# Router logits by expert, shared units moved between the marks, GpSimd's additions behind the norm

### What is the reference?

```python
xn = layernorm(x)
static = xn @ W.T;  k = q = rmsnorm(xn per head) * k_norm_w
# per step: S = lam*S; S += beta * k (x) (v - k^T S); o = q^T S,  v = -static
attn = layernorm(static + o) * o_norm_w + o_norm_b
logits = xn @ router_w.T                       # 8 experts
topk_p, topk_i = top_k(softmax(logits), 2)
for e in range(8):
    moe += square(relu(xn @ w_fc[e].T)) @ w_proj[e].T * combine[:, e]
moe += square(relu(xn @ shared_fc.T)) @ shared_proj.T
out = x + attn + moe
```

### What does the change do?

Logits: the router's weights become the stationary operand (padded with zeros to 32 columns), four column tiles of TensorE take four tiles of 512 tokens at a time, ScalarE copies the result, and TensorE transposes it back to tokens. The bank of the logits is now one of the units' banks, so unit 1 waits for the maximum. Shared units 8 to 15 stand behind the eight groups of `find`; 20 shared units are ahead of the slots in place of 16, and the state pass may start at beat 17 in place of 20. VectorE makes owners, weights and halves between the marks, and the first key products before the names. GpSimd's additions to xs wait for the whole norm. The slots have three xT buffers in place of two.

```diff
-XG, NY, NW = 6, 4, 3
+XG, NX, NY, NW = 6, 3, 4, 3
+LW = 32
+LT = P // LW
-FIRST, SHARED = 12, 16
-PASS_FROM = 20
+FIRST, SHARED = 16, 20
+PASS_FROM = 17
...
+        logT = [hr[1], hs[1]]
-        psS = [bank(n) for n in (3, 4, 3, 7, 4, 0, 1, 4)]
-        pslog = bank(4)[:, 0:NT * E]
+        psS = [bank(n) for n in (3, 4, 3, 7, 3, 0, 1, 4)]
+        pslogT = [bank(2), bank(4)]
+        pslog = flat(ps[1][:, 2:4, :]).rearrange("p (i x) -> p i x", x=LW)[:, :, 0:E]
...
 # GpSimd
             pool.wait_ge(onb_in, 16)
+            pool.wait_ge(xn_made, NG)
+            pool.wait_ge(xna_made, NG)
             for n in range(NG):
-                pool.wait_ge(xn_made, n + 1)
-                pool.wait_ge(xna_made, n + 1)
...
 # ScalarE
             out_of_ps(5)
+            def logits_out(n):
+                act.wait_ge(logT_ps, n + 1)
+                a.copy(logT[n], pslogT[n]).then_inc(logT_made, 1)
+            logits_out(0)
             squares(1)
             out_of_ps(7)
+            logits_out(1)
...
-            for g in range(NT // 4):
-                keys(g)
-            for n in range(9, FIRST + 1):
-                unit(n)
+            for n in range(OHN):
+                if n < OHN // 2:
+                    keys(2 * n)
+                    keys(2 * n + 1)
+                unit(9 + n)
...
 # VectorE: owners(), weights(), halves() hold the lines that stood behind the marks
+            for n in range(OHN):
+                mark(n)
+                if n == 1:
+                    owners()
+                elif n == 2:
+                    weights()
+                elif n == 3:
+                    halves()
+                elif n == 5:
+                    update_keys()
+                    shared_in_xs(2)
             key_products(0)
+            dve.wait_ge(mark_ps, OHN)
+            c.up(v.tensor_scalar(spare, psname[:, 0:SLOTS], 0.5, None, ALU.is_lt))
...
                 if tile_ends(at):
                     norm_a(at // 2 - 1)
-                i = tile_of(n - 1 if n is not None else UNITS - 1 if j == UNITS - FIRST else None)
-                if i is not None and i % 4 == 3:
-                    shared_in_xs(i // 4)
                 solve(lo, mid)
                 norm_before(at)
                 if h is not None:
                     mask_state(h)
                 norm_behind(at)
+                i = tile_of(n - 1 if n is not None else UNITS - 1 if j == UNITS - FIRST else None)
+                if i is not None and i % 4 == 3:
+                    shared_in_xs(i // 4)
                 solve(mid, hi)
...
 # TensorE
-            def logits(g):
-                wait_xnT(pe, g)
-                for i in range(4 * g, 4 * g + 4):
-                    ins = mm(pslog[:, E * i:E * i + E], xnT[:, i, :], rw_sb[:, :], start=True, stop=True)
-                if g == NT // 4 - 1:
+            def logits(n):
+                for g in range(4 * n, 4 * n + 4):
+                    wait_xnT(pe, g)
+                if n == 0:
+                    pe.wait_ge(rw_in, 16)
+                tiles_ = xnT[:, NT // 2 * n:NT // 2 * (n + 1), :].rearrange("p (q c) t -> p c q t", c=LT)
+                for c_ in range(LT):
+                    ins = mm(pslogT[n][c_ * LW:(c_ + 1) * LW, :], rw_sb[:, :], tiles_[:, c_], start=True, stop=True)
+                ins.then_inc(logT_ps, 1)
+            def logits_by_token(n):
+                pe.wait_ge(logT_made, n + 1)
+                to = ps[1][:, 2 + n, :]
+                for q in range(NT // 2 // LT):
+                    ins = tr(to[:, P * q:P * q + P], logT[n][:, P * q:P * q + P], ident[:, :])
+                if n:
                     ins.then_inc(logits_ps, 1)
...
-                if g == 0:
-                    pe.wait_ge(rw_in, 16)
-                else:
-                    logits(g - 1)
-            logits(NT // 4 - 1)
+                if g == 5:
+                    logits(0)
+            logits_by_token(0)
+            logits(1)
...
             up(0)
+            logits_by_token(1)
+            pe.wait_ge(max_made, 1)
             for i in range(2):
                 shared(i)
...
-            for n in range(4):
+            for n in range(OHN // 2):
                 keys(2 * n)
                 keys(2 * n + 1)
                 find(n)
-            for n in range(4, OHN):
+                shared(8 + n)
+            for n in range(OHN // 2, OHN):
                 find(n)
-                if n == 5:
-                    shared(8)
+                shared(8 + n)
             pe.wait_ge(headsum_made, 1)
             gram(0)
-            for i in range(9, FIRST):
-                shared(i)
...
-                mm(psU[i % 2], GS[i % 2], ident[:, :], start=True, stop=False, skip_group_check=True).then_inc(g_ps, 1)
+                tr(psU[i % 2], GS[i % 2], ident[:, :]).then_inc(g_ps, 1)
...
                 if n == SHARED - 1:
                     pe.wait_ge(xs_shared, 2)
-                    for k in range(2):
+                    for k in range(NX):
```

More of the change, by code:

```diff
@@ L223, in build @@
         w_sb = sb("w_sb", [P, D])
-        rw_sb = sb("rw_sb", [P, E])
+        rw_sb = sb("rw_sb", [P, LW])
         knw_sb = sb("knw_sb", [P, 1])
@@ L265, in build @@
         yb1 = sb("yb1", [P, 4, D])
-        slot_sb = sb("slot_sb", [P, XG + 2 + NY, D])
+        slot_sb = sb("slot_sb", [P, XG + NX + NY, D])
         xg = [slot_sb[:, i, :] for i in range(XG)]
-        xT = [slot_sb[:, XG + i, :] for i in range(2)]
-        ys = [slot_sb[:, XG + 2 + i, :] for i in range(NY)]
+        xT = [slot_sb[:, XG + i, :] for i in range(NX)]
+        ys = [slot_sb[:, XG + NX + i, :] for i in range(NY)]
         sh = sb("sh", [P, 4, FF])
         hr, hs = [sh[:, n, :] for n in range(2)], [sh[:, 2 + n, :] for n in range(2)]
+        logT = [hr[1], hs[1]]
         def flat(ap):
@@ L397, in build @@
         ksq_made, fac_ps, fac_read = sem("ksq_made"), sem("fac_ps"), sem("fac_read")
+        rw_zero, logT_ps, logT_made = sem("rw_zero"), sem("logT_ps"), sem("logT_made")
         logits_ps, max_made, exp_made, both_made = sem("logits_ps"), sem("max_made"), sem("exp_made"), sem("both_made")
@@ L462, in _ @@
                     load_x(sp, n, b)
-            sp.dma_start(rw_sb[:, :], rwT).then_inc(rw_in, 16)
+            sp.wait_ge(rw_zero, 1)
+            sp.dma_start(rw_sb[:, 0:E], rwT).then_inc(rw_in, 16)
             sp.dma_start(sfc_sb[:, :], sfcT).then_inc(shared_in, 16)
@@ L509, in _ @@
             g = nc.gpsimd
+            g.memset(rw_sb[:, :], 0.0).then_inc(rw_zero, 1)
             m = Count(masks_made)
@@ L583, in fetch @@
                 if t >= XG:
-                    if t - XG < 2:
+                    if t - XG < NX:
                         pool.wait_ge(xT_ps, t - XG + 1)
                     else:
-                        pool.wait_ge(y_ps, t - XG - 1)
+                        pool.wait_ge(y_ps, t - XG - NX + 1)
                 g.indirect_dma_start(out=xg[t % XG], out_offset=None, in_=table,
@@ L711, in keys @@
                              scale=knw_sb[:, 0:1]).then_inc(kT_made, 1)
-            for g in range(NT // 4):
-                keys(g)
-            for n in range(9, FIRST + 1):
-                unit(n)
+            for n in range(OHN):
[3 more added lines that the diff above has]
+                unit(9 + n)
             def to_T(t):
-                a.copy(xT[t % 2], psX).then_inc(xT_made, 1)
+                a.copy(xT[t % NX], psX).then_inc(xT_made, 1)
             def key_squares(n):
@@ L819, in _ @@
                     act.wait_ge(y_ps, t + 1)
-                    if t + 2 < SLOTS:
-                        to_T(t + 2)
+                    if t + NX < SLOTS:
+                        to_T(t + NX)
                     if t >= NY:
@@ L909, in _ @@
             dve.wait_ge(logits_ps, 1)
-            lg = by_e(pslog)
+            lg = pslog
             link(v.tensor_reduce(st[:, 0, :], lg, AX.X, ALU.max))
@@ L1012, in update_keys @@
                                 ALU.mult).then_inc(kw_made, 1)
-            for n in range(OHN):
-                mark(n)
-                if n == 5:
[L1017 to L1042, removed]
@@ L1045, in _ @@
[L1045 to L1056, removed]
             def key_products(g):
@@ L1075, in key_products, with owners @@
                 ins.then_inc(kp_made, 1)
-            key_products(0)
+            def owners():
+                link(v.tensor_tensor(past, slot_no.unsqueeze(2).to_broadcast([P, SLOTS, E]),
+                                     tiles[:, 1:2, :].to_broadcast([P, SLOTS, E]), ALU.is_ge))
+                link(v.tensor_reduce(owner_f, past, AX.X, ALU.add))
+                link(v.tensor_scalar(owner_f, owner_f, float(E - 1), None, ALU.min))
+                v.tensor_copy(owner[:, :], owner_f).then_inc(owner_made, 1)
@@ new lines, in weights @@
+            def weights():
+                dve.wait_ge(exp_made, 1)
+                link(v.tensor_reduce(st[:, 2, :], ex, AX.X, ALU.add))
+                link(v.reciprocal(wgt[:, 0, :], st[:, 2, :]))
```

(41 more changed lines are left out.)

### What does the profiler show before the change?

The page is one execution under the profiler, slowest core; times in us unless marked ns, Lnnn a source line. Parts: engine busy times, 40 slices in busy tenths (PEclk is TensorE's granted clock), DMA queues, the critical chain, the costliest instruction groups (busy, mean ns, idle before and its releaser), DMA issues.

```text
span 474.3 us, 10180 instructions
## 1 busy us (share of the span) xinstructions
PE 399.0 (84%) x3244; PEld 305.3 (64%) x3244; DVE 359.6 (76%) x731; ACT 314.1 (66%) x840; POOL 184.0 (39%) x199
## 2 busy tenths in 40 slices
PE   0599989698999898989888899788999887787883
PEld 0599777476877675666466666465666555566672
DVE  5958966929898997888896999696889842333993
ACT  2446963135576566777677887757877878888771
POOL 5422300050337765455355555446555442210000
PEclk9999985579899999999999999999999999999997
DMA  8320000160233433322223233323233333029114
GB/s 223 112 82 0 2 0 1 48 229 7 83 96 107 125 104 101 102 88 93 78 80 100 87 98 98 93 64 101 80 87 109 94 102 88 20 88 281 32 37 112
DMA packets 37827, 41.90 MB, mean 88 GB/s; under 512 B 5168, under 2 KB 26032, under 8 KB 37648
## 3 DMA queue, kind: packets, MB, share of 16 engines
q1 hardware_dynamic: 28752, 29.83, 21.4%
q0 software_dynamic: 4544, 9.32, 6.5%
q10 hardware_dynamic: 4480, 2.10, 1.8%
HBM read 32.38 MB, written 8.85 MB: 87 GB/s over the span
## 4 chain that ended last, share of the span: by engine, by line
PE 47%; ACT 20%; DVE 19%; issue 10%; DMA 1%; ACTq 0%; DVEq 0%
PE ps L1292 15%; PE ps L1387 7%; ACT xn L761 7%; DVE tmp L1100 5%; PE ps L1328 4%; ACT sh L671 4%; PE ps L1315 4%; PE ps L1375 3%; PE ps L1257 3%; DVE tmp L1119 3%; DVE xs L1199 3%; PE ps L1446 2%; PE ps L1432 2%; ACT ps L750 2%; ACT slot_sb L719 2%
## 5 line engine op out<-in xcount | busy, mean ns | idle before, releaser
L595 POOL DMA_INDIRECT slot_y<-slot_sb,dest_of x71 | 80.9, 1139 | 131.3 <-ACT slot_sb L824 125.4
L665 ACT ACTIVATE sh<-ps 128x512 f32<-128x512 f32 x103 | 61.3, 595 | 102.5 <-PE ps L1292 102.5
L589 POOL DMA_INDIRECT slot_sb<-table,row_of x71 | 79.1, 1114 | 76.6 <-DVE row_of L1053 43.2
L1292 PE MATMUL ps<-slot_sb,wst 128*128 128x128 f32 x568 | 80.9, 285 | 12.8 <-ACT slot_sb L719 11.5
L1141 DVE TENSOR_TENSOR R<-ps,same 128x512 f32<-128x512 f32 x64 | 44.0, 687 | 56.3 <-PE ps L1446 56.2
L1292 PEld LDWEIGHTS ps<-slot_sb,wst 128*128 128x128 f32 x568 | 69.1, 192 | 25.6 <-ACT slot_sb L719 23.5
L1100 DVE TENSOR_TENSOR tmp<-ps,GY 128x1024 f32<-128x1024 f32 (+3 forms) x88 | 74.8, 876 | 10.5 <-PE ps L1387 9.5
L1328 PE MATMUL ps<-pj_sb,sh 128*128 x568 | 75.3, 276 | 0.0
L1387 PE MATMUL ps<-xn,headsum 128*128 128x512 f32 (+7 forms) x160 | 64.3, 510 | 10.9 <-DVE tmp L1100 5.9
L1328 PEld LDWEIGHTS ps<-pj_sb,sh 128*128 128x128 f32 x568 | 71.9, 197 | 0.4 <-issue 0.4
L761 ACT COPY xn<-ps 32x128 f32<-32x128 f32 x256 | 65.4, 255 | 4.9 <-PE ps L1432 2.3
(11 more groups left out here) (166 smaller groups left out, 518.7 us busy)
## 6 DMA issues: line engine op xcount, KB each, us to landing
wst<-fcT SPq DMA_DIRECT2D x71, 256.0 KB
table<-xn SPq DMA_DIRECT2D x4, 512.0 KB, 3.2
pj_sb<-pjT SPq DMA_DIRECT2D x1, 2048.0 KB, 11.0
KT<-slot_y SPq DMA_DIRECT2D x8, 256.0 KB, 4.7
tmp<-slot_y SPq DMA_DIRECT2D x8, 256.0 KB, 5.1
slot_sb<-table,row_of POOLq DMA_INDIRECT x71, 3.2
slot_y<-slot_sb,dest_of POOLq DMA_INDIRECT x71, 2.3
xs<-x SPq DMA_DIRECT2D x8, 128.0 KB, 4.4
```

Source lines behind the costliest of these rows:

```text
L589: g.indirect_dma_start(out=xg[t % XG], out_offset=None, in_=table, in_offset=bass.IndirectOffsetOnAxis(ap=row_of[:, t:t + 1], axis=0)).the ...
L595: g.indirect_dma_start(out=slot_y, out_offset=bass.IndirectOffsetOnAxis(ap=dest_of[:, t:t + 1], axis=0), in_=ys[t % NY], in_offset=None).t ...
L665: a.activation(hr[n % 2], psH[n % 2], ACT.Relu).then_inc(h_relu, 1)
L1292: ins = mm(psH[n % 2][:, f * P:f * P + P], w[:, f * P:f * P + P], of, start=True, stop=True)
```

### What were the times without the change?

| | before |
|---|---|
| median of 3 runs | 475.38 us (472.36 to 476.1) |
| profiled execution, its own time | 476.03 us |
| its span in the trace | 474.3 us |
| TensorE (PE) busy | 399.0 us, 84% |
| VectorE (DVE) busy | 359.6 us, 76% |
| ScalarE (ACT) busy | 314.1 us, 66% |
| GpSimd (POOL) busy | 184.0 us, 39% |
| mean granted clock of TensorE | 0.955 |

### What did the forecast say?

The prediction took the kernel up to the slots as bound by TensorE, in turn with VectorE during the marks. Logits 3 us, marks 10 and tail 5 made 18 us less: 457 us, range 447 to 468.

### Did it help?

New time over old: 0.954, so faster.

The kernel took 453.07 us (median of 4 runs, 452.64 to 453.87) where the kernel before took 475.74 us in the same comparison: a ratio of 0.954, with an interval of 0.949 to 0.959. The time lies inside the range of the prediction, 4 us under its likeliest value. Three of the terms behind that value (the logits, the marks and the third xT buffer) were far from what the trace shows, in both directions.

What follows compares the result with a forecast made beforehand.

Steps and rivals of the forecast that it cites:

- the logits: TensorE's chain ahead of the marks: 7.6 us of matmuls about halved by column tiles; with copy and wait, 3 us gained.
- the marks: From the marks' begin to the loop: 30 to 35 us in place of 42.7, 10 us less if clock returns early.
- the third xT buffer: In the slots: a third buffer for xT may add a microsecond of gain.
- the tail: Behind the slots: four units fewer; of 7.8 us between VectorE's routed sums and the last shared sum, 5 gained.
- At the old pace: The slots: every slot starts earlier by the time gained ahead, with the pace of the slots unchanged.
- The other side: Marks and tail: eight units at half clock cost 14 us more, passes from beat 17 wait, tail gives nothing: 481 us.

### Why was the prediction right in its sum and wrong in its terms?

The prediction said 457 us: 3 us from the logits, 10 us from the marks and 5 us from the tail, 18 us in all, and outside this sum perhaps 1 us from a third buffer. The traces show 7.3 us up to the marks, 3.5 from there to the first slot sent, 5.9 between the first and the last slot and 5.5 behind it, 22.2 us of span. The time fell into the range because one term that was too large stood against two that were too small; that is luck, and not a sum that was understood.

**The main cause.** The change is 22.7 us faster (453.07 against 475.74 us) through five parts at five places, and no single one carries it. Each was undone alone, in runs where the kernel before took 474.4 to 476.3 us (the span after the change is 452.1 us; what it grew by is given). The shared units put ahead of the slots, with the earlier state pass: 459.9 us without, 5.7 us of span. The logits by expert: 458.3 us without, 5.0 us. The third xT buffer: 458.3 us without, 4.4 us. VectorE's small work between the marks: 457.1 us without, 3.8 us, of which 1.5 us were there before that work began. GpSimd's additions held back: 455.9 us without, 2.9 us more in the median, not clear of the noise; the span of its profiled execution, the fastest of four, grew by only 0.2 us. The parts act on each other, so these figures divide the gain only roughly. Two smaller pieces of the edit were not run by themselves: the new place of VectorE's shared sums within a beat, and a transpose in place of a product with the identity.

**The logits: right in kind, too small.** The prediction counted 3 us, and took the chain's blocks of 0.95 us for the logits, 7.6 us in all. Those were the transposes; the logits were the blocks beside them, one of 1.88 us, five of 1.51 and a last double one of 3.21, 12.6 us. In column tiles they take 1.91 and 1.10 us, and 1.2 us for the transposes back. With the logits alone put back the marks began 5.1 us later, with GpSimd's additions alone put back 2.4 us later; the sum, 7.5 us, is close to the 7.3 us by which the marks came earlier. For GpSimd's additions the prediction had no term.

**The marks: the step that failed.** The prediction counted on 10 us from the marks' begin to the loop, 42.7 us cut to 30 or 35, if the units brought the clock back early. The clock came back, full from 63 us on, and the stretch still took 38.7 us (55.58 to 94.25 us). Its chain is eight units, 15.5 us where 14.4 were counted; the eight groups of marks' matmuls, 16.6 us; and 6.6 us of other work. In 30 to 35 us, eight units leave 16 to 21 us for everything else, and the groups alone filled that. The forecast comes out only if they get shorter at full clock with the rest, and they did not. A group in the chain before (start us, us, what), and the stretch in which it lies, with the granted clock (0.50) third from the end:

```profile
76.68 2.05 PE ps L1375 x8
```

```profile
76.00:80.00 4.00, 4.00 (x18) 2.46 (x17) 1.96 (x6) 1.96 (x2) 0.00 (x0) 0.50 0.00 0
```

A group in the chain after, at a granted clock of 1.00:

```profile
77.28 2.05 PE ps L1420 x8
```

The operands of these matmuls lay 16 bytes apart. With the marks packed side by side a group lasted 0.67 us in TensorE's timeline at full clock and 1.12 us at half clock, where it lasted 2.22 and 2.23 us with the scattered marks (the timeline counts the overlap with the neighbours in, the chain does not). So the groups waited for their operands and not for the clock. The packed kernel was not faster as a whole (453.30 us): VectorE's row marks then took 1218 ns in place of 686, and TensorE waited for them. The Trainium skill, page "SBUF — State Buffer", section "Door 1: The DMA port swizzle", says that SBUF is read in lines of 16 bytes, that each access that crosses to a new line pays a penalty, and that bfloat16 can stride for free up to 8 elements. Here the step was 8 elements, each in a new line. This case's trace agrees with the penalty (2.22 us against 0.67 packed); a step of exactly 8 elements was not free here.

The half clock had cost a part of the stretch before. Three blocks of key transposes in its chain took 1.71 us each, and the first sums of keys 3.54 us; after the change, at full clock, such blocks took 0.87 and 1.61 us. That gave back about 4.4 us. Another 4.92 us were TensorE's idle time ahead of the first sums of keys, which is gone with VectorE's new order, also in a run with the added units moved away; with VectorE's small work put back behind the marks 1.73 us of it return. Against this stand the added units. With four units moved back behind the slots, and only one unit late between the marks, the stage from the marks to the first send took 54.7 us (56.75 to 111.41), against 62.3 in the kernel before and 58.8 after the change. So the units did not give time in this stage, they cost 4.1 us in it, over half of their 7.2 us. The clock needed no units to stay full in the first half of the marks: it was 1.00 from 60 to 72 us in that run.

**The slots' pace: missed.** "At the old pace", with a microsecond from the third buffer, was wrong. TensorE's waits for ScalarE's copies into xT fell from 11.5 to 3.2 us between 115 and 420 us, and the slots took 288.4 us from first to last send in place of 294.3. With the third buffer alone taken away they took 294.2 us again, and the wait was 14.3 us. The first slot was then sent 1.5 us earlier, so the buffer is worth 4.4 us of span. That was readable before: a wait of 11.5 us, in 23 pieces, at one line on the chain.

**The tail: right in size, by another way.** The prediction read VectorE's sums with the routed outputs as over at 458.8 us, 7.8 us ahead of the last shared sum, and took 5 of them. They went on until 463.8 us, so less was to be had there. The rest lay behind the last sum. Before, ScalarE was bound to the last units until about 465 us, and only then issued its 16 stores of the output, 0.42 us each, one behind the other; the span ended 7.0 us behind VectorE's last sum. With no units left at the end ScalarE starts its stores at 439.9 us, and the span ends 2.9 us behind that sum. These 4.1 us are most of the 5.5 us of the stage. With the units back behind the slots it was 7.0 us again.

**The other side.** The feared case, eight units at half clock and passes that wait, so that the tail gives nothing back, did not come. The clock was low (0.85 and 0.58) from 57 to 63 us, and of the eight units only the first was slow: 2.96 us in place of 1.79. The tail gave its 5.5 us back. What the earlier passes are worth alone is not shown, as they were put back only together with the units.

### What carries over to other kernels?

Before a stage is priced at a faster clock, look whether one instruction in it already took the same time at both clocks; then something else limits it, here its scattered operands, and the clock gives nothing back. Work that is moved away from the end can be worth more than its own time, when the engine that it leaves also issues the last stores. And in a trace the line number says which operation a block is: take it from the listing before its duration goes into a sum.

### What was not expected of the hardware?

- A group of eight bfloat16 matmuls on operands 16 bytes apart took 2.05 us of the chain at 1.2 GHz and at 2.4 GHz alike (1.8 ns for each of 142 columns). In TensorE's timeline it lasted 2.23 and 2.22 us; packed, 1.12 us at 1.2 GHz and 0.67 us at 2.4 GHz.
- Some operations of VectorE during GpSimd's addition of 128 x 1024 elements (2.34 us) were held until it ended: one took 2.31 us in place of 0.17. Eight BATCH_NORM_AGGREGATE beside such an addition took 0.64 us, as without it.
- A bfloat16 comparison of 128 x 1024 elements on VectorE took 686 ns with its repeated operand in packed rows of 8, and 1218 ns with the operand repeated along the row.
